# Two PSUM banks for the second products of expert tiles 7 to 11, and another order of the steps around them

## The chip, the cores and the metric

The kernel runs on one core of a Trainium2 chip. A core has five engines that run their own instruction streams and meet only at semaphores: TensorE (PE in the profile, its weight loads PEld), VectorE (DVE), ScalarE (ACT), GpSimd (POOL) and SyncE (SP, which here only issues DMAs). TensorE writes to PSUM, eight banks of 128 partitions by 512 fp32 numbers; VectorE and ScalarE read it. The metric is the time of one execution on the device in microseconds (us), the median of the runs.

## The reference

One layer: a cross attention onto a context, a causal self attention, and a mixture of eight experts of which each row uses two. The change concerns the experts.

```python
# x: 64 x 32 x 256, so 2048 rows of 256
x = x + cross_attention(layernorm(x), ctx)
x = x + self_attention(layernorm(x))
def ffn(x, gate_W, W1, b1, W2, b2):          # on layernorm(x)
    x_flat = x.reshape(-1, d_in)             # 2048 x 256
    gates = softmax(x_flat @ gate_W)
    tk_g, tk_i = top_k(gates, 2)
    tk_g = tk_g / (tk_g.sum(-1, keepdims=True) + 1e-08)
    cw = sum(one_hot(tk_i, E) * tk_g[..., None], axis=1)
    out = x_flat
    for e in range(E):                       # E = 8
        h = relu(x_flat @ W1[e] + b1[e])     # 256 -> 512
        out = out + cw[:, e:e+1] * (h @ W2[e] + b2[e])   # 512 -> 256
    return out
x = x + ffn(layernorm(x))
```

## The kernel before

**Groups.** The 2048 rows go through both attentions and the gating as 16 groups of 128 rows, in a software pipeline. A group's rows are then scattered (by indirect DMA, `scatter`, L568) into a table of slots in DRAM, ordered by expert. `slots` holds for each place the row's number, its weight and where the result goes.

**Tiles.** The expert part works on tiles of 128 slots of one expert, 39 in all. Tiles 0 to 11, the early tiles, take only rows of the first 12 groups, so that they run while the last groups are still in their attentions. Tiles 12 to 38, the late tiles, take what is left, and need the slots of all 16 groups. In what follows the steps of a tile t are named by letters:

- *ids t*: SP reads the tile's table row and loads 128 slots (L479, L482); for late tiles only after the scatters of all groups have landed.
- *g t*: GpSimd issues the indirect DMA that gathers the tile's rows into `xg`, a ring of four (`gather`, L597). `scatter_out`, here *so t* (L608), is the indirect DMA that writes the tile's scaled result into `choice_rows`.
- *T t*: TensorE turns the rows (`turn_rows`, two transposes, L1153) into a bank `turn`; ScalarE copies them to `xgT` (`expert_xT`, *xT t*, L758).
- *u t*: the first product (`up_first` and `up_rest`, or `up`, L1390), 8 products of fp32 which the trace shows as 16 matmuls, into bank `xa` of the tile's parity. ScalarE has before that copied the expert's weights to one of two buffers (`current_w1`, *w1 t*, L752).
- *h t*: VectorE adds the bias (`hidden`, L1087); *r t*: ScalarE's relu (`relu`, L735).
- *d t*: the second product (`down_first` and `down_rest`, L1417 for early tiles; in the loop of late tiles L1441), 4 products which the trace shows as 8 matmuls, into the bank that `down_bank` names. Each half of it reads the tile's expert number into a register first (L1379).
- *eo t*: VectorE adds the second bias and scales the result (`expert_out`, L1098, L1102).

The work buffers of a tile alternate by parity, so most steps of tile t wait for a step of tile t-2. The trace names them by the memory they share: `ctxT` is `xg`, `xgT`, `hid` and `exp_out`, and `ctx_in` the current expert weights; `w` is `w1` or `w2`.

**Banks.** While groups are still running, PSUM is full: `sa2` serves the self attention and `gp` the gating. For the 12 early tiles `down_bank` is therefore `turn1` alone, and `turn_bank` is `turn0` alone. So d t has to wait in `down_first` until eo t-1 has read the bank:

```python
else:
    pe.wait_ge(s["exp_out_ready"], t.count(1))
```

For late tiles `down_bank` alternates between `sa2` and `gp`, and `turn_bank` between `turn0` and `turn1`.

**Order.** What an engine does after the pipeline of groups is written out by hand: on each of TensorE, ScalarE, VectorE and GpSimd a call of `run` lists (step, tile or group) pairs, in which the last groups and the early tiles are mixed, up to the first steps of tiles 12 to 15. Each engine then enters `tiles`, a loop over the late tiles, in which TensorE's turn for tile t is u t+1, T t+2, d t. An instruction that waits holds up all that stands behind it on its engine.

Of the kernel before, what the change touches and what calls it, by code (L numbers as in the profile page):

```python
# [23 lines left out]
G = N // P  # L24
# [173 lines left out]
def perceiver_layer(nc, x, ctx, consts, slots_init, xWq, xbq, xWk, xbk, xWvT, xbv, WqT, bq, WkT, bk, WvT, bv, WoT, bo,  # L198
# [4 lines left out]
    with ExitStack() as stack:  # L203
# [140 lines left out]
        turn = [ps("turn0"), ps("turn1")]  # L344
# [5 lines left out]
        exp_bank = [sa[2], gp]  # L350
# [4 lines left out]
        def down_bank(t):  # L355
            return turn[1] if isinstance(t.i, int) and t.index() < EARLY else exp_bank[t.pair]

# [28 lines left out]
        s = {n: sem(n) for n in names.split()}  # L386
# [10 lines left out]
        def _(sp):  # L397
# [116 lines left out]
        def _(pool):  # L514
# [91 lines left out]
            def scatter_out(t):  # L606
# [9 lines left out]
                (rstd3, group(15)), (scatter, group(13)), (scatter_out, early(3)), (gather, early(11)), (scatter, group(14)),  # L616
                (scatter, group(15)), (scatter_out, early(4)), (gather, early(12)), (gather, early(13)), (scatter_out, early(5)),
                (scatter_out, early(6)), (scatter_out, early(7)), (scatter_out, early(8)), (scatter_out, early(9)), (residual3, group(14)),
                (scatter_out, early(10)), (scatter_out, early(11)), (gather, early(14)), (residual3, group(15)), (gather, early(15)))

# [7 lines left out]
        def _(act):  # L628
# [125 lines left out]
            def expert_xT(t):  # L754
# [15 lines left out]
                (relu, early(6)), (current_w1, early(9)), (expert_xT, early(10)), (relu, early(7)), (current_w1, early(10)),  # L770
                (expert_xT, early(11)), (current_w1, early(11)), (current_w1, early(12)), (relu, early(8)), (expert_xT, early(12)),
                (relu, early(9)), (relu, early(10)), (relu, early(11)), (current_w1, early(13)), (expert_xT, early(13)))
            tiles(act, step)
# [6 lines left out]
        def _(dve):  # L780
# [327 lines left out]
            def last_table(g):  # L1108
# [24 lines left out]
                (own_slots, group(15)), (hidden, early(7)), (last_table, group(15)), (expert_out, early(5)), (hidden, early(8)),  # L1133
                (hidden, early(9)), (expert_out, early(6)), (hidden, early(10)), (expert_out, early(7)), (routed_sum, group(15)),
                (expert_out, early(8)), (expert_out, early(9)), (hidden, early(11)), (expert_out, early(10)), (expert_out, early(11)),
                (hidden, early(12)))
            tiles(dve, step)
# [10 lines left out]
        def _(pe):  # L1148
# [271 lines left out]
            def down_first(t):  # L1420

                if t.index() == 0:
                    pe.wait_ge(w2_in, E * 16)
                    pe.wait_ge(s["table_ready"], 1)
                else:
                    pe.wait_ge(s["exp_out_ready"], t.count(1))
                pe.wait_ge(s["hid_ready"], t.count())
                down_half(t, 0)
# [4 lines left out]
            def step(t, following, after, ahead):  # L1433
# [26 lines left out]
                (turn_rows, early(10)), (up_rest, early(8)), (up_first, early(9)), (turn_rows, early(11)), (up_rest, early(9)),  # L1460
                (down_first, early(6)), (up_first, early(10)), (up_rest, early(10)), (up_first, early(11)), (down_rest, early(6)),
                (up_rest, early(11)), (turn_rows, early(12)), (up_first, early(12)), (up_rest, early(12)), (down_first, early(7)),
                (down_rest, early(7)), (down_first, early(8)), (down_rest, early(8)), (down_first, early(9)), (down_rest, early(9)),
                (down_first, early(10)), (down_rest, early(10)), (down_first, early(11)), (down_rest, early(11)))
            pe.wait_ge(s["exp_out_ready"], EARLY)
            turn_rows(early(EARLY + 1))
            tiles(pe, step)
# [29 lines left out]
```

## Time and profile before

| | |
|---|---|
| runs | 446.85 us median of 3 (441.24, 446.85, 447.09) |
| the profiled execution | 447.52 us, of which the traced span is 445.7 |
| granted TensorE clock, mean of the span | 0.97 of 2.4 GHz |
| busy: PE, PEld, DVE, ACT, POOL | 391.8, 327.5, 247.8, 215.4, 180.9 us |

The first 290 us are the groups with the early tiles between them. From 324 us to 419 us TensorE runs the loop of late tiles, and from 419 us to the end the results are read back from `choice_rows`, added and stored. The change lies in the stretch between, from 290 us to 324 us, where the hand-written lists end.

### The profile page before, as it was taken

Reading aid. Unit: us, or ns where it says so; the run is one execution under the profiler, and the core shown is the slowest. Engines: PE = TensorE matmul, PEld = TensorE weight load, DVE = VectorE, ACT = ScalarE, POOL = GpSimd, SP = SyncE. Lnnn points to the kernel's source line nnn. Section 1 sums busy time; section 2 is a strip of 40 time slices with the busy share of each in tenths; the row PEclk is TensorE's granted clock in tenths of the full one; section 3 lists DMA queues with packets and bytes.
Section 4 is the critical chain, followed back from the end, with each engine's and each line's share of the span. In section 5 each row is a group of like instructions: output and inputs, shape, how many; then the busy total and the mean of one; then the engine's idle time right before and its main releaser. Section 6 shows DMA issues by size and latency. Waiting matters only on the chain.

```text
span 445.7 us, 13467 instructions
## 1 busy us (share of the span) xinstructions
PE 391.8 (88%) x4814; PEld 327.5 (73%) x4814; DVE 247.8 (56%) x922; ACT 215.4 (48%) x488; POOL 180.9 (41%) x266
## 2 busy tenths in 40 slices
PE   8669999999999999999998999966599999999800
PEld 7547778777777777877766888865489999999600
DVE  1335666777677777777787456721333333333345
ACT  1434466555655566655654465521355555555200
POOL 1111225354534544354443457631545555554300
PEclk9998999999999999999999999999999999999955
DMA  7973455434745466353531212111122222222189
GB/s 232 261 178 108 102 151 191 137 94 143 180 134 143 108 171 175 124 154 98 180 114 40 54 49 73 38 40 36 48 64 72 70 73 73 73 71 73 36 267 311
DMA packets 49501, 52.76 MB, mean 118 GB/s; under 512 B 16800, under 2 KB 36576, under 8 KB 49440
## 3 DMA queue, kind: packets, MB, share of 16 engines
q1 hardware_dynamic: 42512, 39.78, 31.3%
q0 software_dynamic: 4768, 10.28, 7.5%
q10 hardware_dynamic: 2176, 2.10, 1.5%
q8 instruction: 28, 0.46, 0.5%
q14 instruction: 17, 0.14, 0.2%
HBM read 42.65 MB, written 9.76 MB: 118 GB/s over the span
## 4 chain that ended last, share of the span: by engine, by line
PE 71%; DMA 13%; issue 5%; DVE 4%; ACT 2%; POOL 1%; SPq 1%; ACTq 1%; DVEq 0%; POOLq 0%
PE xa L1390 14%; PE sa L1209 6%; PE turn L1178 6%; PE sa L1441 5%; PE gp L1441 5%; DMA ctx_in<-in_ctx 5%; PE turn L1417 4%; PE xa L1282 4%; PE sa L1153 3%; PE xa L1209 3%; PE xa L1294 3%; PE sa L1251 3%; PE sa L1356 3%; DMA w<-choice_rows 2%; PE xa L1153 2%
## 5 line engine op out<-in xcount | busy, mean ns | idle before, releaser
L1390 PE MATMUL xa<-ctxT,ctx_in 128*128 128x128 f32 x624 | 79.1, 279 | 1.3 <-ACT ctxT L758 1.2
L1390 PEld LDWEIGHTS xa<-ctxT,ctx_in 128*128 128x128 f32 x624 | 77.4, 195 | 3.6 <-issue 1.6
L608 POOL DMA_INDIRECT choice_rows<-exp_scaled,ids x39 | 38.2, 980 | 60.8 <-DVE exp_scaled L1102 58.6
L645 ACT COPY ctxT<-turn 128x512 f32<-128x512 f32 x64 | 37.3, 589 | 23.6 <-PE turn L1178 23.6
L597 POOL DMA_INDIRECT ctxT<-normed_rows,ids x39 | 37.9, 972 | 24.6 <-DMA ids<-slots 14.1
L752 ACT COPY ctx_in<-w 128x1024 f32 x39 | 40.6, 1045 | 10.7 <-issue 7.3
L524 POOL TENSOR_TENSOR var_eps<-mean_var,eps 128x1 f32<-128x1 f32 x48 | 9.8, 204 | 87.6 <-DVE mean_var L787 85.7
L1087 DVE TENSOR_TENSOR ctxT<-xa,b_cols 128x512 f32<-128x512 f32 x39 | 26.9, 691 | 32.8 <-PE xa L1390 26.0
L1178 PE MATMUL turn<-cst,ctx_in 128*128 128x128 f32 x256 | 39.1, 278 | 4.2 <-DMA ctx_in<-in_ctx 3.3
L758 ACT COPY ctxT<-turn 128x256 f32<-128x256 f32 x39 | 14.5, 372 | 49.5 <-PE turn L1153 44.7
L568 POOL DMA_INDIRECT slots<-slot_row,place_slot x32 | 32.1, 1005 | 11.3 <-issue 10.3
L735 ACT ACTIVATE ctxT<-ctxT 128x512 f32<-128x512 f32 x39 | 24.5, 630 | 23.8 <-DVE ctxT L1087 14.8
L1178 PEld LDWEIGHTS turn<-cst,ctx_in 128*128 128x128 f32 x256 | 29.8, 142 | 7.8 <-DMA ctx_in<-in_ctx 2.8
L1417 PE MATMUL turn<-w,ctxT 128*128 x96 | 25.6, 397 | 8.3 <-DVE ctxT L1098 6.4
L909 DVE SCALAR_TENSOR_TENSOR k_heads<-sa,b_cols,k_ropes 128x512 f32<-128x512 f32 x32 | 22.7, 747 | 14.7 <-PE sa L1209 14.6
L531 POOL TENSOR_TENSOR x_bv<-x_in,xbv_rows 128x256 f32<-128x256 f32 x16 | 11.7, 731 | 44.4 <-PE sa L1328 38.0
L526 POOL TENSOR_TENSOR rstd<-var_eps,power 128x1 f32<-128x1 f32 x48 | 26.8, 559 | 3.8
L1441 PE MATMUL sa<-w,ctxT 128*128 x112 | 26.7, 381 | 0.3 <-issue 0.3
L1417 PEld LDWEIGHTS turn<-w,ctxT 128*128 128x128 f32 x96 | 16.6, 192 | 13.4 <-issue 12.0
L683 ACT COPY v_heads<-sa 32x256 f32<-32x256 f32 x64 | 23.8, 372 | 2.7 <-PE sa L1251 2.1
L1441 PE MATMUL gp<-w,ctxT 128*128 x104 | 24.6, 379 | 0.0
L791 DVE TENSOR_SCALAR xn<-x,mean_var,rstd 128x256 f32<-128x256 f32 x32 | 13.5, 422 | 18.6 <-POOL rstd L526 18.6
(165 smaller groups left out, 816.8 us busy)
## 6 DMA issues: line engine op xcount, KB each, us to landing
ctx_in<-in_ctx SPq DMA_DIRECT2D x16, 1024.0 KB, 6.5
w<-in_W SPq DMA_DIRECT2D x16, 512.0 KB, 5.1
x_in<-in_x SPq DMA_DIRECT2D x16, 128.0 KB
ctx_last<-in_ctx SPq DMA_DIRECT2D x16, 128.0 KB
normed_rows<-xn SPq DMA_DIRECT2D x16, 128.0 KB, 2.1
w<-choice_rows ACTq DMA_DIRECT2D x8, 256.0 KB, 7.9
w<-choice_rows SPq DMA_DIRECT2D x8, 256.0 KB, 7.1
out<-x SPq DMA_DIRECT2D x8, 256.0 KB, 6.3
```

The source lines that it names most:

```text
L526: nc.gpsimd.tensor_tensor(rstd[:, n - 1], var_eps[:, n - 1], power[:], ALU.pow).then_inc(s[f"rstd{n}"], 1)
L568: nc.gpsimd.indirect_dma_start(out=slots, out_offset=bass.IndirectOffsetOnAxis(ap=place_slot[:, c.p, k:k + 1], axis=0), in_=slot_row[:, c. ...
L597: nc.gpsimd.indirect_dma_start(out=xg[:, t.ring], out_offset=None, in_=rows, in_offset=bass.IndirectOffsetOnAxis(ap=ids[:, t.slot, 0:1], a ...
L608: nc.gpsimd.indirect_dma_start(out=choice_rows, out_offset=bass.IndirectOffsetOnAxis(ap=ids[:, t.slot, 2:3], axis=0), in_=exp_scaled[:, t. ...
L645: nc.scalar.copy(ctxT[:, g.p, b, :, 0:S - 1], turn[(b + 1) // 2 % 2][:].rearrange("p (c k) -> p c k", c=DC)).then_inc(s["ctxT_ready"], 1)
L752: nc.scalar.copy(w1_now[:, t.pair].unsqueeze(1), w1[:, bass.ds(e, 1)]).then_inc(s["w1_ready"], 1)
L1087: nc.vector.tensor_tensor(hid[:, t.pair].unsqueeze(1), xa[t.pair][:].rearrange("p (e c n) -> p e c n", e=1, c=HID // P), b1_cols[:, bass.d ...
L1178: last = nc.tensor.transpose(turn[(b + 1) // 2 % 2][:, (c * SK + k) * P:(c * SK + k + 1) * P], ctx_in[:, g.p, b, k, c * P:(c + 1) * P], ident)
L1209: last = mm(bank[:, at + m * P:at + (m + 1) * P], w[:, k, m * P:(m + 1) * P], src[:, k], start=(k == 0), stop=(k == DC - 1))
L1390: last = mm(xa[t.pair][:, m * P:(m + 1) * P], w1_now[:, t.pair, k, m * P:(m + 1) * P], xgT[:, t.pair, k], start=(k == 0), stop=(k == DC - 1))
L1417: last = mm(down_bank(t)[:, 0:D].unsqueeze(1), hid_relu[:, t.pair, k], w2[:, bass.ds(e, 1), k], start=(k == 0), stop=(k == HID // P - 1))
L1441: last = mm(down_bank(t)[:, 0:D].unsqueeze(1), hid_relu[:, t.pair, k], w2[:, bass.ds(e, 1), k], start=(k == 0), stop=(k == HID // P - 1))
```

## The change

For tiles 7 to 11 (`APART` = 7) `down_bank` is `gp` or `sa2` by the tile's parity, as for late tiles. By then both must be out of the groups' use, so `down_first` of tile 7 waits for the last group's `x2_ready` and `places_ready`; tile 8 waits for neither reader, and tiles 9 to 11 wait for eo t-2 in place of eo t-1. T 13, the first to use `turn1` again, waits for eo 6. It stood behind a wait for eo 11 and is now an entry of the list.

```diff
+APART = 7
...
         def down_bank(t):
-            return turn[1] if isinstance(t.i, int) and t.index() < EARLY else exp_bank[t.pair]
+            return turn[1] if isinstance(t.i, int) and t.index() < APART else exp_bank[t.pair]
...
             def turn_rows(t):
                 if isinstance(t.i, int) and 0 < t.index() <= EARLY:
                     pe.wait_ge(s["xgT_ready"], t.index())
+                if isinstance(t.i, int) and t.index() == EARLY + 1:
+                    pe.wait_ge(s["exp_out_ready"], APART)
...
                 if t.index() == 0:
                     pe.wait_ge(w2_in, E * 16)
                     pe.wait_ge(s["table_ready"], 1)
-                else:
+                elif t.index() < APART:
                     pe.wait_ge(s["exp_out_ready"], t.count(1))
+                elif t.index() == APART:
+                    pe.wait_ge(s["x2_ready"], G)
+                    pe.wait_ge(s["places_ready"], G)
+                elif t.index() >= APART + 2:
+                    pe.wait_ge(s["exp_out_ready"], t.count(2))
                 pe.wait_ge(s["hid_ready"], t.count())
                 down_half(t, 0)
...
-                (down_first, early(10)), (down_rest, early(10)), (down_first, early(11)), (down_rest, early(11)))
-            pe.wait_ge(s["exp_out_ready"], EARLY)
-            turn_rows(early(EARLY + 1))
+                (down_first, early(10)), (down_rest, early(10)), (turn_rows, early(13)), (down_first, early(11)), (down_rest, early(11)))
```

The rest of the diff is the ends of the four lists. TensorE's was d 6 (first half), u 10, u 11 (first half), d 6 (second half), u 11 (second half), T 12, u 12, d 7, d 8, d 9, d 10, d 11, T 13. It becomes d 6, u 10, d 7, u 11, d 8, T 12, d 9, u 12, d 10, T 13, d 11. In the order before, TensorE's rows from u 12 (on `xa0`) to the first half of d 8 are:

```order
L1153 MATMUL turn0<-cst,ctxT 128x128 [waits gathered0,xgT_ready]
L1153 MATMUL turn0<-cst,ctxT 128x128
L1390 MATMUL xa0<-ctxT,ctx_in 128x128 [waits xgT_ready,w1_ready,hid_biased]
L1390 MATMUL xa0<-ctxT,ctx_in 128x128 x7
L1379 TENSOR_LOAD table [waits hid_ready,exp_out_ready]
...
L1417 MATMUL turn1<-w2,ctxT 128x256
...
L1379 TENSOR_LOAD table [waits hid_ready,exp_out_ready]
```

After the change TensorE has, from the end of u 10 to T 12, which waits for g 12 (`gathered0`):

```order
L1380 TENSOR_LOAD table [waits hid_ready,places_ready,x2_ready]
...
L1420 MATMUL gp<-w2,ctxT 128x256
...
L1393 MATMUL xa1<-ctxT,ctx_in 128x128 [waits xgT_ready,w1_ready,hid_biased]
L1393 MATMUL xa1<-ctxT,ctx_in 128x128 x7
L1380 TENSOR_LOAD table [waits hid_ready]
...
L1420 MATMUL sa2<-w2,ctxT 128x256
...
L1154 MATMUL turn0<-cst,ctxT 128x128 [waits gathered0,xgT_ready]
L1154 MATMUL turn0<-cst,ctxT 128x128
```

So d 7 and d 8 now stand ahead of the wait for g 12, in two banks, with u 11 between them; no second product waits for the one directly before it.

GpSimd's list before, from so 4 to g 14 (which waits for `ids_loaded2`) and g 15:

```order
L608 DMA choice_rows<-exp_scaled,ids 26624x256 [waits exp_scaled_ready]
L597 DMA ctxT<-normed_rows,ids 128x256 [waits scores,xgT_ps,spare_stored,ids_loaded0,rows_stored1,rows_stored0]
L597 DMA ctxT<-normed_rows,ids 128x256 [waits ids_loaded1,xgT_ps]
L608 DMA choice_rows<-exp_scaled,ids 26624x256 [waits exp_scaled_ready] x5
L559 TENSOR_TENSOR x3<-x2,xn3 128x256 [waits xn3_ready]
L608 DMA choice_rows<-exp_scaled,ids 26624x256 [waits exp_scaled_ready] x2
L597 DMA ctxT<-normed_rows,ids 128x256 [waits ids_loaded2,xgT_ps]
```

and after the change, again from so 4 on:

```order
L609 DMA choice_rows<-exp_scaled,ids 26624x256 [waits exp_scaled_ready] x3
L598 DMA ctxT<-normed_rows,ids 128x256 [waits scores,xgT_ps,spare_stored,ids_loaded0,rows_stored1,rows_stored0]
L598 DMA ctxT<-normed_rows,ids 128x256 [waits ids_loaded1,xgT_ps]
L609 DMA choice_rows<-exp_scaled,ids 26624x256 [waits exp_scaled_ready]
L598 DMA ctxT<-normed_rows,ids 128x256 [waits ids_loaded2,xgT_ps]
L609 DMA choice_rows<-exp_scaled,ids 26624x256 [waits exp_scaled_ready]
L598 DMA ctxT<-normed_rows,ids 128x256 [waits ids_loaded3,xgT_ps]
```

so 5 and so 6 have moved ahead of g 12, and g 14 and g 15 from behind so 11 to behind so 7 and so 8. ScalarE's list ends r 8, w1 12, r 9, w1 13, xT 12, r 10, r 11, xT 13 (before: w1 12, r 8, xT 12, r 9, r 10, r 11, w1 13, xT 13), and VectorE's h 10, `routed_sum` of the last group, eo 7, h 11, eo 8, eo 9, eo 10, h 12, eo 11 (before: h 10, eo 7, `routed_sum`, eo 8, eo 9, h 11, eo 10, eo 11, h 12). Nothing is computed that was not computed before.

## Rows read from the trace of the kernel before

**Rows 1.** The page: TensorE's busy tenths in 40 slices of the span.

```profile
PE   8669999999999999999998999966599999999800
```

**Rows 2.** Windows: stretch, length, busy us per engine, granted clock, DMA.

```profile
295.00:300.00 5.00, 2.26 (x16) 1.89 (x15) 1.69 (x3) 1.00 (x2) 3.64 (x4) 0.93 0.32 83
300.00:305.00 5.00, 4.45 (x21) 3.87 (x19) 0.41 (x1) 0.52 (x1) 0.32 (x1) 0.73 0.12 30
...
325.00:419.00 94.00, 94.00 (x654) 88.66 (x652) 36.71 (x75) 49.44 (x73) 45.78 (x47) 1.00 0.23 69
```

**Rows 3.** Timeline of TensorE: start, us, instruction, [idle before, releaser].

```profile
290.34 1.13 PE L1417 MATMUL turn<-w,ctxT 128*128 x4 [0.82 <-DVE ctxT L1098]
...
293.98 1.03 PE L1417 MATMUL turn<-w,ctxT 128*128 x4
...
298.04 0.41 PE L1153 MATMUL turn<-cst,ctxT 128*128 128x128 f32 x2 [2.13 <-DMA ctxT<-normed_rows,ids]
299.06 3.54 PE L1390 MATMUL xa<-ctxT,ctx_in 128*128 128x128 f32 x16 [0.61 <-ACT ctxT L758]
302.39 2.06 PE L1417 MATMUL turn<-w,ctxT 128*128 x8
305.81 2.04 PE L1417 MATMUL turn<-w,ctxT 128*128 x8 [1.36 <-DVE ctxT L1098]
...
318.80 0.44 PE L1153 MATMUL turn<-cst,ctxT 128*128 128x128 f32 x2 [0.63 <-DVE ctxT L1098]
319.85 2.02 PE L1390 MATMUL xa<-ctxT,ctx_in 128*128 128x128 f32 x16 [0.61 <-ACT ctxT L758]
323.48 0.44 PE L1153 MATMUL turn<-cst,ctxT 128*128 128x128 f32 x2 [1.61 <-DMA ctxT<-normed_rows,ids]
324.24 1.99 PE L1441 MATMUL sa<-w,ctxT 128*128 x8 [0.32 <-issue]
...
335.31 0.38 PE L1153 MATMUL turn<-cst,ctxT 128*128 128x128 f32 x2
```

**Rows 4.** The chain that ended last: start, us, what held it.

```profile
292.61 1.65 DMA ids<-slots
...
295.10 2.80 DMA ctxT<-normed_rows,ids
...
302.59 1.86 PE turn L1417 x8
...
305.02 0.78 issue
...
342.94 0.22 PE turn L1153 x2
343.16 1.73 PE gp L1441 x8
344.89 1.78 PE xa L1390 x16
```

**Rows 5.** Timeline of VectorE: scaling of tile 5, bias of tile 6.

```profile
289.57 0.35 DVE L1102 TENSOR_SCALAR exp_scaled<-ctxT,ids 128x256 f32<-128x256 f32 x1
...
295.16 0.42 DVE L1098 TENSOR_TENSOR ctxT<-turn,b_rows 128x256 f32<-128x256 f32 x1 [3.25 <-PE turn L1417]
```

**Rows 6.** Timeline of GpSimd: g 13, g 14, so 12, g 17.

```profile
296.74 0.97 POOL L597 DMA_INDIRECT ctxT<-normed_rows,ids  x1 [0.65 <-issue]
...
320.67 0.98 POOL L597 DMA_INDIRECT ctxT<-normed_rows,ids  x1 [0.30 <-issue]
...
327.47 0.99 POOL L608 DMA_INDIRECT choice_rows<-exp_scaled,ids  x1 [2.66 <-DVE exp_scaled L1102]
328.76 0.97 POOL L597 DMA_INDIRECT ctxT<-normed_rows,ids  x1 [0.30 <-issue]
```

**Rows 7.** Timeline of ScalarE: weights of tile 11, relu of tile 8.

```profile
290.19 1.04 ACT L752 COPY ctx_in<-w 128x1024 f32 x1 [0.26 <-issue]
...
295.05 0.63 ACT L735 ACTIVATE ctxT<-ctxT 128x512 f32<-128x512 f32 x1 [0.63 <-PE turn L1417]
```

More of the change, by code:

```diff
@@ L616, in _ @@
                 (rstd3, group(15)), (scatter, group(13)), (scatter_out, early(3)), (gather, early(11)), (scatter, group(14)),
-                (scatter, group(15)), (scatter_out, early(4)), (gather, early(12)), (gather, early(13)), (scatter_out, early(5)),
-                (scatter_out, early(6)), (scatter_out, early(7)), (scatter_out, early(8)), (scatter_out, early(9)), (residual3, group(14)),
-                (scatter_out, early(10)), (scatter_out, early(11)), (gather, early(14)), (residual3, group(15)), (gather, early(15)))
+                (scatter, group(15)), (scatter_out, early(4)), (scatter_out, early(5)), (scatter_out, early(6)), (gather, early(12)),
+                (gather, early(13)), (scatter_out, early(7)), (gather, early(14)), (scatter_out, early(8)), (gather, early(15)),
+                (scatter_out, early(9)), (residual3, group(14)), (scatter_out, early(10)), (residual3, group(15)), (scatter_out, early(11)))
             def step(t, following, after, ahead):
@@ L770, in _ @@
                 (relu, early(6)), (current_w1, early(9)), (expert_xT, early(10)), (relu, early(7)), (current_w1, early(10)),
-                (expert_xT, early(11)), (current_w1, early(11)), (current_w1, early(12)), (relu, early(8)), (expert_xT, early(12)),
-                (relu, early(9)), (relu, early(10)), (relu, early(11)), (current_w1, early(13)), (expert_xT, early(13)))
+                (expert_xT, early(11)), (current_w1, early(11)), (relu, early(8)), (current_w1, early(12)), (relu, early(9)),
+                (current_w1, early(13)), (expert_xT, early(12)), (relu, early(10)), (relu, early(11)), (expert_xT, early(13)))
             tiles(act, step)
@@ L1133, in _ @@
                 (own_slots, group(15)), (hidden, early(7)), (last_table, group(15)), (expert_out, early(5)), (hidden, early(8)),
-                (hidden, early(9)), (expert_out, early(6)), (hidden, early(10)), (expert_out, early(7)), (routed_sum, group(15)),
-                (expert_out, early(8)), (expert_out, early(9)), (hidden, early(11)), (expert_out, early(10)), (expert_out, early(11)),
-                (hidden, early(12)))
+                (hidden, early(9)), (expert_out, early(6)), (hidden, early(10)), (routed_sum, group(15)), (expert_out, early(7)),
+                (hidden, early(11)), (expert_out, early(8)), (expert_out, early(9)), (expert_out, early(10)), (hidden, early(12)),
+                (expert_out, early(11)))
             tiles(dve, step)
@@ L1460, in _ @@
                 (turn_rows, early(10)), (up_rest, early(8)), (up_first, early(9)), (turn_rows, early(11)), (up_rest, early(9)),
-                (down_first, early(6)), (up_first, early(10)), (up_rest, early(10)), (up_first, early(11)), (down_rest, early(6)),
-                (up_rest, early(11)), (turn_rows, early(12)), (up_first, early(12)), (up_rest, early(12)), (down_first, early(7)),
-                (down_rest, early(7)), (down_first, early(8)), (down_rest, early(8)), (down_first, early(9)), (down_rest, early(9)),
-                (down_first, early(10)), (down_rest, early(10)), (down_first, early(11)), (down_rest, early(11)))
-            pe.wait_ge(s["exp_out_ready"], EARLY)
-            turn_rows(early(EARLY + 1))
+                (down_first, early(6)), (down_rest, early(6)), (up_first, early(10)), (up_rest, early(10)), (down_first, early(7)),
+                (down_rest, early(7)), (up_first, early(11)), (up_rest, early(11)), (down_first, early(8)), (down_rest, early(8)),
+                (turn_rows, early(12)), (down_first, early(9)), (down_rest, early(9)), (up_first, early(12)), (up_rest, early(12)),
+                (down_first, early(10)), (down_rest, early(10)), (turn_rows, early(13)), (down_first, early(11)), (down_rest, early(11)))
             tiles(pe, step)
```

## The prediction

> **What bounds the kernel now.** First I read the page's slices: TensorE is nearly full throughout, but for two or three slices of 11 us around 300 us and the end [rows 1]. Then the windows around that hole. From 325 to 419 us TensorE is busy 94.00 of 94.00 us at a granted clock of 1.00; from 295 to 300 us it is busy 2.26 of 5 us, and from 300 to 305 us its clock is 0.73 [rows 2]. So the late loop is bound by TensorE itself, at 0.22 + 1.73 + 1.78 = 3.73 us per tile [rows 4], and a microsecond taken out ahead of it moves the end by a microsecond, unless the loop then finds its gathers late.
>
> Then TensorE's timeline [rows 3]. Here the reader is to see three kinds of loss between d 6 at 290.34 and d 12, the loop's first second product, at 324.24. (1) It stands 2.13 us for g 12, which cannot be earlier: the ids of tile 12 are loaded at 292.61, when the last scatter has landed, and the gather lands at 295.10 + 2.80 = 297.90 [rows 4]. (2) u 12 behind that wait takes 3.54 us where u 13 takes 2.02: a part of it ran at the 1.2 GHz level. (3) d 7 to d 11 follow each other with 1.36 us of idle before d 8 and three more like it, each ended by VectorE's eo of the tile before, since all use `turn1`. Last come T 13 (0.63, for eo 11), u 13 (0.61, for xT 13) and T 14 (1.61, for g 14, which stands behind so 11 in GpSimd's list).
>
> **The change part by part.** *TensorE's work stays the same*: d 6 to d 11, u 10 to u 13, T 12 to T 14. A u takes 1.78 and a T 0.22 where nothing waits [rows 4]. For a d there are three rows: 1.73 in the loop, 1.86 for d 7 right behind u 12, where its halves are issued apart, as they are in the new order [rows 4], and 2.04 to 2.06 alone [rows 3]. I take 1.86, as the nearest. Sum: 6 x 1.86 + 4 x 1.78 + 3 x 0.22 = 11.16 + 7.12 + 0.66 = 18.94 us. The stretch takes 324.24 - 290.34 = 33.90 us now, so 14.96 us are there to win. With 1.73 it is 15.7, with 2.06 13.8.
>
> *Do the new waits let TensorE run through?* I lay the new order end to end from 290.34 (lists, and so times, are the same up to there) and ask of each step what it waits for.
> - d 6 to 292.20, u 10 to 293.98, d 7 to 295.84. d 7 waits for the last group's x2 and places, done before this stretch opens, and for r 7, done before d 6.
> - u 11 to 297.62, d 8 to 299.48. d 8 needs r 8, and that needs d 6 (its buffer's reader) and h 8. Before, r 8 came at once behind d 6: its second half ran from 293.98 to 295.01 [rows 3], r 8 from 295.05 [rows 7], held up by nothing else. So now about 292.3 + 0.63 = 292.9, 4.7 us early.
> - T 12 at 299.48. g 12 lands at 297.90 if GpSimd issues it as now: 1.6 us early. so 5 and so 6 are now in front. so 5 is free from the start (exp_scaled of tile 5 ends at 289.92 [rows 5]). eo 6 starts 0.15 us behind d 6's end (295.01 to 295.16 [rows 3, 5]) and its two steps take 0.42 and 0.35, so its result is there at about 293.2, and so 6 has GpSimd from 293.5 to 294.5, by the 0.99 and 0.30 of so 12 and g 17 [rows 6]. The ids land at 294.26 and g 12 issues at 295.10 [rows 4]: the step in front fits, with 0.3 us to spare and those 1.6 us behind it. I cost the move at nothing; without that cover T 12 would wait.
> - d 9 to 301.56, u 12 to 303.34. d 9 needs eo 7, d 7's end plus about 1, 297, and r 9, also behind d 7. u 12 needs xT 12: T 12 to u 12 took 299.06 - 298.04 = 1.02 us with nothing between [rows 3], and d 9 covers that with 0.8 us over. w1 13 now stands ahead of xT 12 on ScalarE, and waits for u 11, which ends 1.9 us before T 12 starts; a copy of weights takes 1.04 [rows 7].
> - d 10 to 305.20, T 13, d 11 to 307.28, u 13 to 309.06, T 14, d 12 at 309.28. d 10 waits for eo 8 (d 8 ended 3.9 us before) and r 10, d 11 for eo 9 (3.9 us) and r 11; a reply through VectorE takes 1.36 us with the read of the expert's number [rows 3]. T 13 needs g 13, issued at 296.74 [rows 6], so there by 299.5. u 13 needs xT 13, 1.02 after T 13, covered by d 11. T 14 needs g 14, which moves from 320.67 [rows 6] to behind so 7, near 299 us, and lands 7 us early.
>
> So the waits of kind (1) to (3) go, and u 12 has no idle before it, so no reason to run at the lower level. The clock's part is inside the sum: 3.54 - 1.78 = 1.76 of the 14.96.
>
> *The loop behind.* Its gathers hang on so t: g 17 issues at 328.76 right behind so 12 at 327.47 and lands 2.80 later, at 331.56; T 17 wants it at 335.31 [rows 3, 4, 6]. That margin of 3.75 us counts from d 12, and d 12 moves with it. The loop keeps its 3.73 us per tile. The reading back and adding behind 419 us are not touched.
>
> Sum: 447.52 - 14.96 = 432.6 for the profiled execution. That one is 0.67 above the median of the runs, so the median goes from 446.85 to **431.9 us**. Two per cent, about what a measurement of this kernel can tell from no change, is 8.9 us.
>
> **The rivals.**
> *The gather of tile 12 comes late.* GpSimd's list is in order: if so 6 waits longer for its data, or the ids share the DMA engines with so 5's rows, g 12 slips. For: only 0.3 us to spare at the issue. Against: 1.6 us more at TensorE, and the two indirect DMAs in front together take 2 x 1.29 us [rows 6], most of it in a time when GpSimd waits for the ids anyway. If both are paid behind the ids, T 12 waits 2.6 - 1.6 = 1 us, and if u 12 then drops its clock again, 1.8 more: about 434.7.
> *The change does not do what it says: second products still wait at each turn.* The bank is free, but the engines in order behind it (VectorE has h 11, h 12 between the eo's, ScalarE w1 13 between the relus) answer late, or the read of the expert's number shows: 0.78 us from VectorE's end to the product [rows 4]. Six such reads are 4.7 us, and the wait for g 12 is still covered: 431.9 + 4.7 = 436.6. Against it: each reply above has 0.8 us or more.
> *The clock drops where banks alternate.* If d 6 to T 14 ran at the 1.2 GHz level, their 18.94 us would grow as u 12 did against u 13, by 3.54 / 2.02 = 1.75, to 33.2: 446.2, no change. Against: the loop alternates `sa2` and `gp` in every tile at a clock of 1.00 [rows 2]. The Trainium skill has this rule (TensorE: Matmul & The Clock Gate, "A second HAM failure mode: psum-queue depth-cycling"): a kernel that went through PSUM banks in every iteration made TensorE idle briefly so often that its clock swung between the two levels. By that rule the new order is in danger; the row of the loop does not agree with it.
> *Slower: the ring of four gathers binds the loop.* The new order brings so 7 to so 11 and g 13 to g 16 into the same 15 us, and the loop starts without the lead it had. g t+4 hangs on so t-1, and T t+4 comes three tiles later, so once a gather lands later than 2.80 + 3.75 = 6.55 us, every further microsecond costs a third of one per tile, over the 23 tiles whose gathers the loop issues: 7.7 us. The gain is eaten at 8.5 us of landing; at 9.5 the time is 431.9 + 22.6 = 454.5. Against: three times the landing that the trace shows, in a loop whose DMA share is 0.23 [rows 2].
>
> **How the numbers follow.** The forecast gets 0.69, the late gather 0.12, the waits that stay 0.11, the clock 0.05, the ring 0.03. Faster by over 2% is below 437.9: the first two wholly, most of the third: 0.87, and I take 0.04 off for a stall that none of them names: 0.83. Within 2%: the clock, the rest of the third and most of that 0.04: 0.14. Slower: 0.03. The range takes in the third case with the 2.06 us price of a d, 436.6 + 1.2 = 437.8, and up to 438.5; below, the price of 1.73 gives 431.1, and one of the three runs lay 5.6 below the others, of which the median of a few runs may take half: 428.5. What lies outside are the clock, the ring and unnamed stalls, some 0.13.
>
> **What the profile of the changed kernel would show.** If right: no idle of TensorE over 0.4 us from d 6 to the end of the loop, d 12 at about 309.3, the clock 1.00 from 290 us on, T 12 with no wait, u 12 in about 1.8 to 2.0 us, g 14 issued near 299, a span near 430.7. The late gather would show as idle before T 12 put down to the gather. The waits that stay would show as idle of 0.3 to 1 us before several d's, put down to VectorE, ScalarE or issue. The clock would show in the windows from 290 to 310. The ring would show as idle before T 16 and later, put down to gathers. I would be wrong altogether if something ahead of 290 us moved, since both lists are the same up to there.

## The result, and the profile after

| | before | after |
|---|---|---|
| median of 4 runs each | 446.88 us (441.24 to 447.09) | 432.60 us (429.91 to 433.84) |
| the profiled execution, its span | 447.52, 445.7 us | 429.91, 428.1 us |
| granted clock, mean of the span | 0.97 | 0.97 |

The medians lie 14.3 us apart, where 15.0 were forecast. The ratio of the runs is 0.9713 with a 95% interval of 0.9665 to 0.9760; on 446.88 us that is a gain of 12.8 us (10.7 to 15.0). After's lines have numbers 1 to 8 higher: d is L1420 (in the loop L1449), u L1393, T L1154, g L598, so L609, eo L1099 and L1103, h L1088, r L736, xT L759.

The page of after, TensorE's busy tenths in 40 slices of 10.7 us, answers to [rows 1]:

```profile
PE   8769999999999999999998899999999999999700
```

The hole is gone; behind the first slices, two at 8 tenths stay, between 225 and 246 us, ahead of the change. The windows of after answer to [rows 2] (stretch, length, busy us of PE, PEld, DVE, ACT, POOL, granted clock, DMA share, GB/s):

```profile
290.00:295.00 5.00, 5.00 (x37) 4.72 (x36) 2.39 (x7) 2.31 (x3) 2.43 (x3) 1.00 0.24 67
295.00:300.00 5.00, 5.00 (x33) 4.54 (x32) 1.82 (x5) 2.21 (x4) 3.46 (x4) 1.00 0.39 101
300.00:305.00 5.00, 5.00 (x33) 4.54 (x32) 1.75 (x5) 0.74 (x2) 3.26 (x4) 1.00 0.27 79
...
310.00:400.00 90.00, 90.00 (x631) 85.05 (x630) 35.28 (x72) 48.11 (x71) 45.20 (x47) 1.00 0.23 69
```

TensorE has not a hundredth of idle from 290 to 400 us, and the clock is at its 2.4 GHz level throughout. The chain of after that ended last shows the same step by step (start, us, what held it), and answers to [rows 4]:

```profile
287.46 0.44 DVE ctxT L1099
287.89 0.80 issue
288.69 2.03 PE turn L1420 x8
290.73 1.78 PE xa L1393 x16
292.51 1.73 PE gp L1420 x8
...
296.02 1.73 PE sa L1420 x8
297.75 0.22 PE turn L1154 x2
297.97 1.73 PE gp L1420 x8
...
306.94 0.22 PE turn L1154 x2
307.16 1.73 PE sa L1449 x8
```

From d 6 on every piece is TensorE's own work. Neither VectorE nor "issue" nor a gather holds anything up, and d 7 to d 11 take 1.73 us, as in the loop. GpSimd's timeline of after (start, us, instruction, [idle before, releaser]) answers to [rows 6]: so 6, g 12, g 13, so 7, g 14.

```profile
291.96 0.97 POOL L609 DMA_INDIRECT choice_rows<-exp_scaled,ids  x1 [2.45 <-DVE exp_scaled L1103]
293.23 1.00 POOL L598 DMA_INDIRECT ctxT<-normed_rows,ids  x1 [0.30 <-DMA ids<-slots]
294.54 0.97 POOL L598 DMA_INDIRECT ctxT<-normed_rows,ids  x1 [0.30 <-issue]
295.81 0.99 POOL L609 DMA_INDIRECT choice_rows<-exp_scaled,ids  x1 [0.30 <-issue]
297.11 0.98 POOL L598 DMA_INDIRECT ctxT<-normed_rows,ids  x1 [0.30 <-issue]
```

g 12 is issued directly behind so 6, 4.54 us behind d 6's start (before: 4.76), and g 14 leaves 23.6 us earlier than before. In TensorE's timeline of after, T 12 comes without a wait, and u 12, which took 3.54 us, is dense; this answers to [rows 3]:

```profile
288.69 2.03 PE L1420 MATMUL turn<-w,ctxT 128*128 x8 [0.83 <-DVE ctxT L1099]
...
297.59 0.38 PE L1154 MATMUL turn<-cst,ctxT 128*128 128x128 f32 x2
...
299.54 1.95 PE L1393 MATMUL xa<-ctxT,ctx_in 128*128 128x128 f32 x16
...
307.00 1.89 PE L1449 MATMUL sa<-w,ctxT 128*128 x8
...
310.51 0.38 PE L1154 MATMUL turn<-cst,ctxT 128*128 128x128 f32 x2
```

**Where the time came from.** From d 6 to d 12 it was 33.90 us and is 307.00 - 288.69 = 18.31. From d 6 to T 15, the first step that is dense in every kernel here, it was 37.51 and is 21.82: 15.69 us less. The span fell by 17.6. Of the rest, 1.65 us lie ahead of d 6, where the two kernels are alike, and 0.26 behind T 15. So the profiled pair flatters the change by at least 1.65 us: before's profiled execution is longer than any of its four runs, after's is the shortest of its four.

### The profile page after: what moved, and what is told of

The parts are those of the page before. It is cut to its first block, busy times and chain, and to the rows that moved or that the text cites. A ratio compares the mean times of both kernels' runs of the same rounds, so it can differ in the third digit from the quotient of the medians.

```text
span 428.1 us, 13466 instructions
## 1 busy us (share of the span) xinstructions
PE 387.5 (91%) x4814; PEld 325.2 (76%) x4814; DVE 247.8 (58%) x922; ACT 215.8 (50%) x488; POOL 181.4 (42%) x266
## 4 chain that ended last, share of the span: by engine, by line
PE 75%; DMA 11%; DVE 5%; issue 3%; ACT 2%; SPq 1%; ACTq 1%; POOL 1%; DVEq 0%; POOLq 0%
PE xa L1393 16%; PE sa L1210 6%; PE turn L1179 6%; PE gp L1449 5%; PE sa L1449 5%; DMA ctx_in<-in_ctx 5%; PE xa L1283 4%; PE sa L1154 3%; PE xa L1210 3%; PE xa L1295 3%; PE turn L1420 3%; PE sa L1252 3%; PE sa L1357 3%; DMA w<-choice_rows 2%; PE xa L1154 2%
## 5 line engine op out<-in xcount | busy, mean ns | idle before, releaser
L1393 PEld LDWEIGHTS xa<-ctxT,ctx_in 128*128 128x128 f32 x624 | 76.2, 192 | 2.0
L1393 PE MATMUL xa<-ctxT,ctx_in 128*128 128x128 f32 x624 | 77.4, 275 | 0.1
L609 POOL DMA_INDIRECT choice_rows<-exp_scaled,ids x39 | 37.9, 973 | 51.8 <-DVE exp_scaled L1103 49.6
L1088 DVE TENSOR_TENSOR ctxT<-xa,b_cols 128x512 f32<-128x512 f32 x39 | 27.0, 692 | 33.2 <-PE xa L1393 27.4
L598 POOL DMA_INDIRECT ctxT<-normed_rows,ids x39 | 38.3, 983 | 18.1 <-issue 10.3
L753 ACT COPY ctx_in<-w 128x1024 f32 x39 | 40.6, 1045 | 10.7 <-issue 6.9
L759 ACT COPY ctxT<-turn 128x256 f32<-128x256 f32 x39 | 14.5, 373 | 44.1 <-PE turn L1154 39.2
L569 POOL DMA_INDIRECT slots<-slot_row,place_slot x32 | 32.1, 1004 | 10.9 <-issue 10.0
L736 ACT ACTIVATE ctxT<-ctxT 128x512 f32<-128x512 f32 x39 | 24.6, 630 | 13.4 <-DVE ctxT L1088 10.9
L1449 PE MATMUL sa<-w,ctxT 128*128 x112 | 26.6, 380 | 0.0
L1449 PE MATMUL gp<-w,ctxT 128*128 x104 | 24.6, 379 | 0.0
L1210 PE MATMUL xa<-xn1T,wqk 128*128 128x128 f32 x128 | 19.0, 294 | 4.5 <-ACT xn1T L635 3.7
L1210 PEld LDWEIGHTS xa<-xn1T,wqk 128*128 128x128 f32 x128 | 16.3, 200 | 7.7 <-DVE x L954 3.8
```

The costliest lines, as they stand in the source:

```text
L569: nc.gpsimd.indirect_dma_start(out=slots, out_offset=bass.IndirectOffsetOnAxis(ap=place_slot[:, c.p, k:k + 1], axis=0), in_=slot_row[:, c. ...
L598: nc.gpsimd.indirect_dma_start(out=xg[:, t.ring], out_offset=None, in_=rows, in_offset=bass.IndirectOffsetOnAxis(ap=ids[:, t.slot, 0:1], a ...
L609: nc.gpsimd.indirect_dma_start(out=choice_rows, out_offset=bass.IndirectOffsetOnAxis(ap=ids[:, t.slot, 2:3], axis=0), in_=exp_scaled[:, t. ...
L736: nc.scalar.activation(hid_relu[:, t.pair], hid[:, t.pair], ACT.Relu).then_inc(s["hid_ready"], 1)
L753: nc.scalar.copy(w1_now[:, t.pair].unsqueeze(1), w1[:, bass.ds(e, 1)]).then_inc(s["w1_ready"], 1)
L1088: nc.vector.tensor_tensor(hid[:, t.pair].unsqueeze(1), xa[t.pair][:].rearrange("p (e c n) -> p e c n", e=1, c=HID // P), b1_cols[:, bass.d ...
```

## The experiments

The measure of all is the stretch from d 6 to T 15 in the profiled execution. What follows T 15 took 117.6 to 117.9 us in every run, and d 6 itself started anywhere from 287.33 to 291.09, with TensorE's list of before (287.82 to 290.34) and with the new one alike. (In e6_apart6, which takes a wait of d 6 away, it started at 286.97.) Ratios are to the kernel before, whose medians beside these runs were 442.4 to 443.7 us, and 446.88 beside the first runs of after. Their intervals reach 0.3 to 0.7% to either side. One execution of each kernel was traced, two of before and of after.

| kernel | d 6 to T 15 | median | ratio, 95% interval |
|---|---|---|---|
| before (first profile) | 37.51 us | 446.88 us | 1 |
| before_again | 36.25 | 445.42 (one run) | |
| after | 21.82 | 432.60 | 0.9713, 0.9665 to 0.9760 |
| after_again | 21.82 | 430.40 | 0.9708, 0.9648 to 0.9767 |
| e1_banks | 32.22 | 440.61 | 0.9930, 0.9893 to 0.9967 |
| e2_order | 26.62 | 435.12 | 0.9816, 0.9750 to 0.9882 |
| e3_pool_old | 28.43 | 434.87 | 0.9802, 0.9750 to 0.9855 |
| e9_act_dve_old | 27.15 | 434.95 | 0.9809, 0.9749 to 0.9869 |
| e8_pe_only | 29.83 | 439.23 | 0.9917, 0.9880 to 0.9953 |
| e4_late_gather | 24.91 | 433.31 | 0.9800, 0.9738 to 0.9863 |
| e10_so_behind | 21.81 | 429.15 | 0.9680, 0.9626 to 0.9735 |
| e6_apart6 | 21.84 | 429.41 | 0.9699, 0.9652 to 0.9745 |
| e5_fill | 36.35 | 444.22 | 1.0012, 0.9979 to 1.0045 |
| e11_fill_all | 34.28 | 443.52 | 1.0011, 0.9983 to 1.0038 |

**The banks alone (e1_banks).** The kernel before with the new banks and waits; the four lists stay, and T 13 stays behind d 11.

```diff
+APART = 7
...
-            pe.wait_ge(s["exp_out_ready"], EARLY)
             turn_rows(early(EARLY + 1))
```

> Banks alone: tiles 7 to 11 alternate between gp and sa2 as in the changed kernel, all four lists are those of before. Theory (bank and order are both needed; TensorE's stretch from d 6 to d 12 is set by what stands in its way): T 12 still waits 2.1 us for g 12 and u 12 still runs partly at 1.2 GHz; d 7 to d 10 close up, but h 11 stands behind eo 9 in VectorE's list, so d 11 waits for r 11 some 1.4 us, and g 14 still stands behind so 11, so T 14 waits 2 us or more. Stretch 33.9 to about 28.8 us, time about 441.7, ratio to before 0.989. Rival (the shared bank was the cost, the order adds little): 436 or less, ratio 0.976 or less. Rival (the order is all): 446.9, ratio 1.00.

TensorE's timeline of e1_banks: d 9, d 10, d 11, T 14, d 12:

```profile
302.01 2.12 PE L1420 MATMUL gp<-w,ctxT 128*128 x8
304.07 2.07 PE L1420 MATMUL sa<-w,ctxT 128*128 x8
308.02 2.07 PE L1420 MATMUL gp<-w,ctxT 128*128 x8 [1.89 <-ACT ctxT L736]
...
315.40 0.44 PE L1154 MATMUL turn<-cst,ctxT 128*128 128x128 f32 x2 [2.46 <-DMA ctxT<-normed_rows,ids]
316.19 3.45 PE L1449 MATMUL sa<-w,ctxT 128*128 x8 [0.35 <-issue]
```

Two things came otherwise than expected: T 12 waited 0.86 us and not 2.1, and u 12 took 2.02 us, with no piece at the 1.2 GHz level. d 7 to d 10 close up. Then the old lists bite: d 11 waits 1.89 us for r 11, because h 11 stands behind eo 9, and T 14 waits 2.46 for g 14, which stands behind so 11 (before: 1.61). d 12 behind that runs in part at the 1.2 GHz level (granted clock 0.66 from 315 to 320 us). The banks alone bring 0.7% (3.1 us).

**The order alone (e2_order).** The new lists on one bank; since T 13 now uses that bank too, it goes back behind d 11.

```diff
-APART = 7
+APART = 12
...
-                (down_first, early(10)), (down_rest, early(10)), (turn_rows, early(13)), (down_first, early(11)), (down_rest, early(11)))
+                (down_first, early(10)), (down_rest, early(10)), (down_first, early(11)), (down_rest, early(11)), (turn_rows, early(13)))
```

> Order alone: the changed lists, but all early tiles keep the one bank turn1, so d t waits for eo t-1 again; T 13, which needs that bank, goes behind d 11 and waits for eo 11. Theory: d 7 and d 8 are covered by u 10 and u 11, d 10 by u 12; d 9 has only T 12 between and loses about 1.3 us, d 11 directly behind d 10 about 1.3, T 13 and u 13 behind it 0.6 each. Stretch about 22.5 us against 18.3 with both parts, time about 436.8, ratio to before 0.977. Rival (the banks carry the gain): 442 or more, ratio 0.989 or more. Rival (the banks add nothing): 432.6, ratio 0.968.

TensorE's timeline of e2_order, d 9, d 11 and T 13:

```profile
299.66 2.03 PE L1420 MATMUL turn<-w,ctxT 128*128 x8 [1.14 <-DVE ctxT L1099]
...
306.56 2.03 PE L1420 MATMUL turn<-w,ctxT 128*128 x8 [1.36 <-DVE ctxT L1099]
...
309.22 0.44 PE L1154 MATMUL turn<-cst,ctxT 128*128 128x128 f32 x2 [0.63 <-DVE ctxT L1099]
```

Where a u stands between two second products, one bank does: d 7, d 8 and d 10 wait for nothing. Where only a T or nothing does, the wait for eo returns, and d 12 stands 23.11 us behind d 6. In all 1.8% (8.1 us). Against the two profiles of before, the banks save 4.0 to 5.3 us of the stretch alone and 4.8 beside the new order; the order saves 9.6 to 10.9 alone and 10.4 beside the banks. In the stretch the parts add up, and the order is two thirds; by the ratios it is 0.7 and 1.8 of 2.9%, which agrees within the intervals.

**One, two or three engines' lists old (e3, e9, e8).** Three kernels are the changed one with old lists: GpSimd's in e3_pool_old; ScalarE's and VectorE's in e9_act_dve_old; all three, so that only TensorE's is new, in e8_pe_only.

```diff
 e3_pool_old
-                (scatter, group(15)), (scatter_out, early(4)), (scatter_out, early(5)), (scatter_out, early(6)), (gather, early(12)),
...
+                (scatter, group(15)), (scatter_out, early(4)), (gather, early(12)), (gather, early(13)), (scatter_out, early(5)),
...
 e9_act_dve_old
-                (expert_xT, early(11)), (current_w1, early(11)), (relu, early(8)), (current_w1, early(12)), (relu, early(9)),
...
+                (expert_xT, early(11)), (current_w1, early(11)), (current_w1, early(12)), (relu, early(8)), (expert_xT, early(12)),
...
```

> The changed kernel with GpSimd's list of before alone put back: so 5 and so 6 behind g 12 and g 13, g 14 and g 15 behind so 11. Theory: g 12 as early as with the change (TensorE does not wait at T 12), but g 14 issues near 308 us on the changed kernel's clock of events and lands near 310.7, where T 14 stood at 306.8: TensorE waits about 4 us there, time about 436.6, up to 438.4 if TensorE's clock drops behind that wait. Ratio to before 0.977 to 0.981. Rival (GpSimd's place in the change does not matter): 432.6, ratio 0.968.

> The changed kernel with ScalarE's and VectorE's lists of before put back. Theory: r 9 then stands behind xT 12, so d 9 starts only after T 12, xT 12, r 9 and the read of the expert's number: about 1.9 us of idle before d 9; h 12 stands behind eo 11, so r 12 and d 12 come about 0.7 us late. Time about 435.2, ratio to before 0.974. Rival (these two lists do not matter): 432.6, ratio 0.968.

> The banks and TensorE's list as changed, the other three lists as before. Theory (TensorE's order gains nothing unless the others move with it): d 9 waits for r 9 behind xT 12 (about 1.9 us, with 1.7 for the clock behind it), T 14 for g 14 behind so 11 (about 4 us more), d 12 for r 12: d 6 to T 15 in about 31 to 33 us, no better than the banks alone (32.2), time about 440. Rival (TensorE's list carries most of it): 435 or less.

T 14 and d 12 in TensorE's timeline of e3_pool_old:

```profile
313.47 0.44 PE L1154 MATMUL turn<-cst,ctxT 128*128 128x128 f32 x2 [3.52 <-DMA ctxT<-normed_rows,ids]
314.22 3.67 PE L1449 MATMUL sa<-w,ctxT 128*128 x8 [0.32 <-issue]
```

d 9, u 12 and d 12 in that of e9_act_dve_old:

```profile
300.47 3.54 PE L1420 MATMUL gp<-w,ctxT 128*128 x8 [1.89 <-ACT ctxT L736]
303.80 2.12 PE L1393 MATMUL xa<-ctxT,ctx_in 128*128 128x128 f32 x16
...
312.85 1.99 PE L1449 MATMUL sa<-w,ctxT 128*128 x8 [1.04 <-ACT ctxT L736]
```

d 9, T 14 and d 12 in that of e8_pe_only:

```profile
299.45 2.03 PE L1420 MATMUL gp<-w,ctxT 128*128 x8 [1.89 <-ACT ctxT L736]
...
312.48 0.69 PE L1154 MATMUL turn<-cst,ctxT 128*128 128x128 f32 x2 [3.45 <-DMA ctxT<-normed_rows,ids]
313.23 3.24 PE L1449 MATMUL sa<-w,ctxT 128*128 x8
```

With GpSimd's list old, g 14 leaves at 310.66, behind so 11, and T 14 waits 3.52 us. With ScalarE's old, r 9 stands behind xT 12, which waits for T 12, so that d 9 behind T 12 waits 1.89; with VectorE's old, h 12 stands behind eo 11, and d 12 waits 1.04 for r 12. Each costs about 1% by the ratios, whose intervals overlap a little with after's; in the traced stretch it is 6.6 and 5.3 us, of which a part is the lower clock of d 12 in e3 and of d 9 in e9. With all three old (e8_pe_only) both big waits are there, 1.89 before d 9 and 3.45 before T 14, and by the ratio the kernel is as slow as with the banks alone (0.9917 beside 0.9930). The one traced stretch is 2.4 us shorter than with the banks alone, which the ratios do not show. So TensorE's list is worth little until the lists of the engines that answer it follow.

**Cover of the gather (e4_late_gather, e10_so_behind).** In e4, so 7 too goes ahead of g 12 and g 13; in e10, so 5 and so 6 go behind both, as before.

```diff
 e4_late_gather
-                (scatter, group(15)), (scatter_out, early(4)), (scatter_out, early(5)), (scatter_out, early(6)), (gather, early(12)),
-                (gather, early(13)), (scatter_out, early(7)), (gather, early(14)), (scatter_out, early(8)), (gather, early(15)),
+                (scatter, group(15)), (scatter_out, early(4)), (scatter_out, early(5)), (scatter_out, early(6)), (scatter_out, early(7)),
+                (gather, early(12)), (gather, early(13)), (gather, early(14)), (scatter_out, early(8)), (gather, early(15)),
 e10_so_behind
+                (scatter, group(15)), (scatter_out, early(4)), (gather, early(12)), (gather, early(13)), (scatter_out, early(5)),
+                (scatter_out, early(6)), (scatter_out, early(7)), (gather, early(14)), (scatter_out, early(8)), (gather, early(15)),
```

> The changed kernel with g 12 and g 13 moved behind so 7 as well: g 12 then issues near 296.8 in the changed kernel's times and lands near 299.6, where T 12 stood at 297.59. Theory (1.6 us of cover at T 12, then microsecond for microsecond): TensorE waits about 2 us before T 12, d 9 behind it drops to the 1.2 GHz level for a part as after the 1.89 us wait of the run with the old ScalarE and VectorE lists (+1.65 us): stretch 22 us, 3.5 to 4 us more than the changed kernel. Rival (T 12 is not on the path): no difference.

> The changed kernel with one piece of GpSimd's list put back: g 12 and g 13 ahead of so 5 and so 6, while g 14 and g 15 stay behind so 7 and so 8. It tells which of the two moves on GpSimd cost 4 to 6 us when both were undone. Theory: g 14. Then this run loses only what VectorE's wait for so 5 to land brings (in that run 3.73 us of idle before the scaling of tile 7, and 0.15 us before d 10): 22.0 to 22.3 us from d 6 to T 15, time within 1 us of the changed kernel, ratio 0.971. Rival (so 5 and so 6 are the move that counts): 434 to 435, ratio 0.98.

d 6, T 12 and d 9 in TensorE's timeline of e4_late_gather, and g 12 in GpSimd's:

```profile
287.33 2.06 PE L1420 MATMUL turn<-w,ctxT 128*128 x8 [0.80 <-DVE ctxT L1099]
...
298.43 0.41 PE L1154 MATMUL turn<-cst,ctxT 128*128 128x128 f32 x2 [2.01 <-DMA ctxT<-normed_rows,ids]
299.39 2.03 PE L1420 MATMUL gp<-w,ctxT 128*128 x8 [0.55 <-issue]
...
295.42 1.00 POOL L598 DMA_INDIRECT ctxT<-normed_rows,ids  x1 [0.30 <-issue]
```

d 6 and g 12 in the timelines of e10_so_behind:

```profile
287.34 2.03 PE L1420 MATMUL turn<-w,ctxT 128*128 x8 [0.83 <-DVE ctxT L1099]
...
290.62 0.99 POOL L598 DMA_INDIRECT ctxT<-normed_rows,ids  x1 [5.49 <-DMA ids<-slots]
```

In e4 g 12 leaves 8.09 us behind d 6, 3.55 later than in after, and T 12 waits 2.01 us: 3.55 - 2.01 = 1.54 were covered, as the forecast's 1.6. The stretch grows by 3.09: 2.56 of idle before T 12 and d 9, the rest in the steps beside these waits, which no longer run into each other. The piece at the low clock that was expected behind the wait did not come (granted clock 1.00 from 285 to 330 us). In e10 g 12 leaves 3.28 us behind d 6 instead of 4.54, and the stretch is the same to 0.01 us. The four traces in which so 6 stands directly ahead of g 12 and d 6 waits for eo 5 (after, after_again, e2, e9) have 4.53 to 4.55 us there. So the two do set g 12's issue, and the cover hides that wholly; what GpSimd's new list brings is the early place of g 14 and g 15.

**One tile more (e6_apart6).** Tile 6 takes the second bank too.

```diff
-APART = 7
+APART = 6
```

> The changed kernel with APART = 6: tile 6 also leaves turn1 and goes to sa2, so d 6 no longer waits for eo 5, which VectorE does only behind the last table. In the changed kernel's profile that wait is 0.83 us of idle of TensorE. Theory: d 6 starts 0.83 us earlier behind u 9, nothing behind it is late (u 10 needs h 8, which ends near 289.5 there, 0.3 us before u 10 would start), so 0.5 to 0.8 us less than the changed kernel. Rival: h 8 and h 9 stand behind eo 5 on VectorE and hold u 10 and d 7 back, so no difference.

d 6 now follows u 9 directly, and the wait of 0.83 us ahead of it, the last one in after's chain, is gone. As that lies ahead of d 6, it does not show in the stretch; from u 9's second half to T 15 it is 22.73 us beside 23.70 in after_again. The medians, 429.41 and 430.40 us, do not separate at their intervals. Neither this kernel nor e10 can be called better than after.

**The clock by itself (e5_fill, e11_fill_all).** The kernel before, in which TensorE does products that nobody reads where it would wait: 14 ahead of T 12 and 20 ahead of each of d 8 to d 11, and in e11 26 ahead of T 14 as well. (In e5 those 26 were meant too, but do not appear in its trace; the diff shows e11.) Beside them stand the kernels before and after once more, unchanged (before_again, after_again).

```diff
+            def fill(t):
+                if t.index() == EARLY:
+                    pe.wait_ge(s["x2_ready"], G)
+                keep_busy(14 if t.index() == EARLY else 20)
...
+                if isinstance(t.i, int) and t.index() == EARLY:
+                    keep_busy(26)
```

> The kernel before once more, for its profile on the chip of these runs, where its median is 442.5 and not 446.9. Theory A: what varies lies ahead of the stretch (d 6 starts at another time than 290.3), and the stretch from d 6 to d 12 is 33.9 us again. Theory B: part of it is in the stretch: in the banks-alone run g 12 issued 3.55 us after d 6's start and not 4.76, TensorE stood 0.86 us and not 2.13 at T 12, and u 12 took 2.02 and not 3.54. By B the stretch here is 30 to 32 us, with u 12 at 2.0, and the gain of the change is smaller where the ids come early.

> The changed kernel on the same chip, to set beside the experiments. Stretch 18.3 us as in its first profile, whatever g 12 does, since its landing is covered. By theory A of the run of the kernel before: ratio 0.967; by theory B: 0.973 to 0.975, about 431.

> The kernel before with small bf16 products that nobody reads put into TensorE's waits: 14 ahead of T 12, 20 ahead of each of d 8 to d 11, 26 ahead of T 14, each set short enough to end about when the wait ends. No order, bank or wait of the rest is touched. It asks what the clock alone is worth: in the two profiles of the kernel before, one slow piece each followed a wait (u 12 in 3.54 for 2.02 us; d 12 in 3.40 for 1.99 and u 13's successor in 2.26 for 1.95). Theory (the lower level comes from TensorE standing idle): no slow piece, d 6 to T 15 in about 34.5 us instead of 36.3 to 37.5, time 1 to 2 us under before, ratio about 0.997. Rival (it comes from elsewhere): a slow piece still in the profile, no difference.

> The kernel before with the same fillers, and this time also 26 of them ahead of T 14, which the run before lacked: there TensorE stood 1.59 us ahead of T 14 and the slow piece came right behind it (d 12 in 3.17 us, clock 0.66 from 320 to 325 us). Theory: with that wait filled too, d 12 takes 1.9 us and the clock is 1.00 from 290 us to the loop's end; d 6 to T 15 in about 34.5 us, 1.7 us less than in the run before; ratio to before 0.996 to 0.998. Rival: the slow piece stays or moves elsewhere, no difference to before.

d 6, T 12, u 12, T 14, d 12 and u 14 in TensorE's timeline of before_again, which has no filler:

```profile
289.72 1.13 PE L1417 MATMUL turn<-w,ctxT 128*128 x4 [0.83 <-DVE ctxT L1098]
...
296.09 0.41 PE L1153 MATMUL turn<-cst,ctxT 128*128 128x128 f32 x2 [0.81 <-DMA ctxT<-normed_rows,ids]
297.11 2.02 PE L1390 MATMUL xa<-ctxT,ctx_in 128*128 128x128 f32 x16 [0.61 <-ACT ctxT L758]
...
319.92 0.44 PE L1153 MATMUL turn<-cst,ctxT 128*128 128x128 f32 x2 [1.62 <-DMA ctxT<-normed_rows,ids]
320.68 3.40 PE L1441 MATMUL sa<-w,ctxT 128*128 x8 [0.32 <-issue]
323.87 2.26 PE L1390 MATMUL xa<-ctxT,ctx_in 128*128 128x128 f32 x16
```

The filler, T 14, d 12 and u 14 in that of e11_fill_all:

```profile
315.93 1.61 PE L1159 MATMUL sa<-ones 128*128 128x128 bf16 x26
317.73 0.44 PE L1153 MATMUL turn<-cst,ctxT 128*128 128x128 f32 x2 [0.19 <-DMA ctxT<-normed_rows,ids]
318.49 1.99 PE L1443 MATMUL sa<-w,ctxT 128*128 x8 [0.32 <-issue]
320.31 1.95 PE L1390 MATMUL xa<-ctxT,ctx_in 128*128 128x128 f32 x16
```

In before_again, T 12 waits 0.81 us, u 12 is not slow (2.02 us), and the piece at 1.2 GHz falls on d 12 and u 14 (the granted clock is 0.66 from 320 to 325 us). So d 12 comes 30.96 us behind d 6, as theory B had it; but as the slow piece now lies behind d 12's start, T 15 comes only 1.26 us sooner than in the first profile. after_again repeats the stretch of after, and its ratio, 0.9708, lies between the two theories. In e5 the slow piece falls on d 12 and u 14 too (3.17 and 2.48 us, 0.66). In e11 the clock is 1.00 in every window from 285 to 330 us, and the stretch is 2.07 us shorter than in e5. That fits the theory, but one trace does not show that the filler did it: e2 and e4 wait without a filler, and have no slow piece either. And the median did not move: 1.0011, where 2 us in each execution would be 0.9955, outside the interval. Either the other executions of before mostly do not pay for the clock, or those of e11 pay elsewhere. The traced execution of e11 is 1.8 us shorter than the median of its runs, and the mean granted clock of the span, which is known for every run, averages 0.969 over the runs of e11 and 0.968 over those of before beside it. What the clock alone is worth stays open.

## Why the prediction was right

- **The bound.** TensorE's loop takes 3.73 us per tile as before (T 15 at 310.51, T 16 at 314.24), and what follows T 15 takes 117.6 to 117.9 us in all runs; so what the stretch saved arrived at the end, 15.69 us of the span's 17.6.
- **The work sum.** Forecast 18.94 us from d 6 to d 12, measured 18.31. The mis-sized term is the price of a d: 1.86 was taken from d 7 of before, whose halves are issued apart; they still are in d 7 to d 11 of after, and those take 1.73. Five times 0.13 is the difference. Only d 6, behind its wait, takes 1.87. In before_again the same d 7, behind a u 12 at full clock, takes 1.74 in the chain, so the 0.13 was more likely the end of the slow piece of u 12 than the halves.
- **Cover of T 12.** Right in size (e4: 1.54 us), and needed. The working left so 6 with 0.3 us to spare ahead of g 12, by the late ids of the first profile; in after g 12 goes directly behind so 6, 1.26 us later than e10 shows it without so 5 and so 6 in front, and the cover took that.
- **Replies of VectorE and ScalarE, and g 14.** No d, u or T waits. g 14 left at 297.11, forecast near 299 from a d 6 that started 1.65 us later. e3, e9 and e8 show that the new lists are what makes these replies come in time; the forecast laid them end to end as one, and did not say that leaving out GpSimd's, or VectorE's and ScalarE's together, costs about 4 us by the ratios.
- **A reader that the working did not name.** The scaling in eo t also waits until so t-2 has landed. In e3 that held VectorE's scaling of tile 7 for 3.73 us, and in e10 for 2.44; it cost d 10 0.15 us in e3 and nothing in e10. VectorE in e3:

```profile
300.97 0.35 DVE L1103 TENSOR_SCALAR exp_scaled<-ctxT,ids 128x256 f32<-128x256 f32 x1 [3.73 <-DMA choice_rows<-exp_scaled,ids]
```

- **The clock's 1.76 us** was in the sum as a cost of u 12. Of it 0.24 is not the clock's: u 13, which also stands behind a wait, took 2.02 us at full clock where a dense u takes 1.78. The profiles have such a piece in both traced executions of before, at u 12 in one and at d 12 in the other, and none in after. e11's median does not confirm it as a cost of every execution.
- **The sign of being wrong.** By its letter it came: d 6 moved from 290.34 to 288.69. The runs give no sign that the change did it: d 6 starts at 289.72 in before_again and 288.87 in after_again, and the starts with the old and the new list overlap.
- **The range.** Half of 5.6 below 431.1 is 428.3, not 428.5; nothing hangs on it.
- **The rivals.** The late gather: g 12 did slip, by 1.26 us beside e10, within its cover. The waits that stay: none in after, though e2, e8 and e9 have them. The ring of gathers: no idle up to 400 us. The clock where banks alternate: after alternates `gp` and `sa2` from 292 to 400 us at a granted clock of 1.00. The rule of the Trainium skill (TensorE: Matmul & The Clock Gate, "A second HAM failure mode: psum-queue depth-cycling") is that in a kernel cycling through PSUM banks TensorE idled briefly between groups of products so often that the clock swung. This trace has the alternation without the idle, and no swing; it bears on the banks and not on the idle. From 285 to 330 us of all these traces the clock fell only behind waits.

The mechanism came as forecast; that the median came within 0.7 us is in part luck. The medians gained 14.3 us, 0.7 less than forecast, and the traced stretch 0.7 more; by the ratios the gain is 12.8 us here and 12.9 in after_again, 2 us less than forecast, with the forecast at the edge of the first interval. Two errors of the sum pull against each other: it was made from the longer of two traced executions of before, which differ by 1.26 us in the stretch (37.51 and 36.25), and it priced five d's 0.13 us too high. That the longer sample accounts for the smaller gain of the runs is argued, not shown.

## What to carry to other kernels

Where the order of several engines is written out by hand, a second buffer and a new order on the bound engine bring little until the lists of the engines that answer it follow: here the banks with TensorE's list alone bring 0.8% of 2.9%. To know whether a moved transfer is free, find its cover in the consumer's list and take it away once; and measure a change between two points where the bound engine is dense, since here the start of that stretch moved by up to 3.8 us from run to run, more than some of the edits were worth.

## What the runs showed of the hardware

- The piece at the 1.2 GHz level does not belong to one wait. It came behind idle of 2.13 and 0.61 us (u 12 in the first profile of before), 1.62 and 0.32 (d 12, before_again), 1.59 and 0.32 (d 12, e5), 2.46 and 0.35 (d 12, e1), 1.89 (d 9, e9), 3.45 (T 14 and d 12, e8) and 3.52 and 0.32 (d 12, e3). It did not come behind 1.89 at the same d 9 in e8, nor behind 1.61 and 0.32 at the same d 12 in the first profile of before, nor behind 2.01 and 0.55 in e4. What decides it these runs do not show.
- g 12, which waits for the ids of tile 12, is issued 4.76 us behind d 6 in one execution of before and 3.41 in another, so the wait of T 12 was 2.13 us in one and 0.81 in the other. From the issue of the last scatter to that of g 12 it took 9.30 us in the first, and 7.60 to 8.07 in the seven other executions in which no so 5 and so 6 stand in front. The 33.90 us that the forecast started from was a long sample.
- d 6 starts between 287.33 and 291.09 us in runs whose first 280 us are nearly the same program and in which it waits for eo 5. The granted clock of the first 50 us differs too (1.00 and 0.93 in two halves of it in the first profile of before, 0.85 and 0.88 in before_again), but not in step with it: before_again's d 6 is the earlier. The cause was not looked into.
